# A decoder kernel: new step order and one norm in the 64-value cross-attention, new step order in the masked self-attention, extra matmuls ahead of nine stages

### Which function is being tuned?

```python
def _layernorm(x, axis=-1, eps=1e-05):
    m = jnp.mean(x, axis=axis, keepdims=True)
    v = jnp.var(x, axis=axis, keepdims=True)
    return (x - m) / jnp.sqrt(v + eps)
...
    x = x + _L2_xattn_ref(ctx_1024, mask_BxS2_bf1, _layernorm(x, axis=-1), L2_xattn_gm, L2_xattn_bm, L2_xattn_gl, L2_xattn_bl, L2_xattn_Wq, L2_xattn_Wk, L2_xattn_Wv, L2_xattn_Wo)
    x = x + _L2_ffn_ref(_layernorm(x, axis=-1), L2_ffn_gate_w, L2_ffn_w1, L2_ffn_b1, L2_ffn_w2, L2_ffn_b2)
    x = x + _L3_attn_ref(_layernorm(x, axis=-1), L3_attn_mask, L3_attn_Wq_down, L3_attn_Wkv_down, L3_attn_Wq_up, L3_attn_Wk_up, L3_attn_Wv_up, L3_attn_Wout)
```

### What was edited?

- Stage 7, `order` and the loops of ACT and DVE: the second turned block of a half-step is moved behind the values (even half-steps) or the sum (odd ones), keys are made two groups ahead at the end of odd half-steps, and the key tile has three buffers instead of two. One division in four waits until the maxima of the next half-step are done.
- Stage 7, opening: norm 9 (the stage's own) is left out; norm 10 runs on x with the variance `v(1 + eps) + eps^2` in place of `v + eps`, which gives what the two norms in a row gave. The mask is prepared while POOL works.
- Stage 9, `order_masked`: `oT`, `y` and `o_tp` are put on other half-steps, `o_tp` on the one that has no `turn`.
- Stages 1 to 6 and 8 to 10: PE runs 15 matmuls of 128x128 by 512 columns in bf16 into bank 5 after the previous stage has ended and before it turns `h`; nothing reads their result.

```diff
@@ -149,9 +149,9 @@
     consts = new("consts")
     dchain, achain, pchain = new("dve_chain"), new("act_chain"), new("pool_chain")
     norms = 15
-    ln_var = counter("ln_var", [1] * norms)
-    ln_rstd = counter("ln_rstd", [1] * norms)
-    ln_h = counter("ln_h", [1] * norms)
+    ln_var = counter("ln_var", [int(n != 9) for n in range(norms)])
+    ln_rstd = counter("ln_rstd", [int(n != 9) for n in range(norms)])
+    ln_h = counter("ln_h", [int(n != 9) for n in range(norms)])
     ln_tp = counter("ln_tp", [0 if n in (9, 14) else 2 for n in range(norms)])
     ln_hT = counter("ln_hT", [0 if n in (7, 8, 9, 10, 14) else 2 for n in range(norms)])
     x_done = counter("x_done", [1] * N_SUB)
@@ -204,7 +204,8 @@
 
         return {6: 8, 7: 6, 8: 7}.get(n, n)
 
-    def norm_vector(dve, n, src=x, dst=h, affine=None):
+    def norm_vector(dve, n, src=x, dst=h, affine=None, twice=False, meanwhile=None):
+
         for j in range(NT):
             dve.bn_stats(stats[:, j, :], src[:, j, :]).then_inc(dchain, 1)
             chained[dchain.name] = chained.get(dchain.name, 0) + 1
@@ -212,7 +213,13 @@
         for j in range(NT):
             ins = dve.bn_aggr(mv[:, j, :], stats[:, j, :])
         link(dve, dchain, ins)
-        dve.tensor_scalar(veps[:, :], mv[:, :, 1], EPS, None, ALU.add).then_inc(ln_var.sem, 1)
+        if twice:
+
+            dve.tensor_scalar(veps[:, :], mv[:, :, 1], 1.0 + EPS, EPS * EPS, ALU.mult, ALU.add).then_inc(ln_var.sem, 1)
+        else:
+            dve.tensor_scalar(veps[:, :], mv[:, :, 1], EPS, None, ALU.add).then_inc(ln_var.sem, 1)
+        if meanwhile:
+            meanwhile(dve)
         dve.wait_ge(ln_rstd.sem, ln_rstd.at(made(n), 1))
         for j in range(NT):
             ins = dve.tensor_scalar(dst[:, j, :], src[:, j, :], mv[:, j, 0:1], rstd[:, j:j + 1],
@@ -783,15 +790,15 @@
                     if v % n == 3 and last(d):
                         yield "oT", d // NQ, 0
                 else:
+                    if v % n == 1 and last(d):
+                        yield "oT", d // NQ, 0
                     if v % n == 0 and last(d - 1):
-                        yield "oT", (d - 1) // NQ, 0
-                    if v % n == 1 and last(d - 1):
                         yield "y", (d - 1) // NQ, 0
                     if 0 <= o < G:
                         yield "av", o, v % n
                     if t % n == 0 and 0 <= t // n - 1 < G:
                         yield "turn", t // n - 1, 0
-                    if v % n == 1 and 0 <= d < G:
+                    if v % n == 0 and 0 <= d < G:
                         yield "o_tp", d, 0
                 if t % n == n - 1 and t // n < G:
                     yield "split", t // n, 0
@@ -1811,7 +1818,7 @@
         qT = tmp[:, 3072:3584].rearrange("p (s q) -> p s q", s=2)
         maskb = tmp[:, 6144:6144 + B * KV // 2].bitcast(BF16).rearrange("p (b n) -> p b n", b=B)
         v = ksf[:, 0:3 * KV].rearrange("p (s t n) -> p s t n", s=3, t=KT)
-        kT = ksf[:, 3 * KV:5 * KV].rearrange("p (s n) -> p s n", s=2)
+        kT = tmp[:, 3584:3584 + 3 * KV].rearrange("p (s n) -> p s n", s=3)
         wq = ksf[:, 4096:5120]
         wk = ksf[:, 5120:6144]
         oT = ksf[:, 6144:8192].rearrange("p (r q) -> p r q", r=PR)
@@ -1842,18 +1849,21 @@
 
             yield "key", 0
             yield "val", 0
+            yield "key", 1
             for u in range(2 * LG + 3):
-                t, g = u - 1, u // 2 + 1
+                t, g = u - 1, u // 2
                 if u < 2 * LG:
                     yield "score", u
                 if 0 <= t < 2 * LG:
                     yield "turn", 2 * t
-                    yield "turn", 2 * t + 1
-                if u % 2 == 0 and g < LG:
-                    yield "key", g
-                    yield "val", g
+                if u % 2 == 0 and g + 1 < LG:
+                    yield "val", g + 1
                 if u % 2 and 0 <= (u - 3) // 2 < LG:
                     yield "sum", (u - 3) // 2
+                if 0 <= t < 2 * LG:
+                    yield "turn", 2 * t + 1
+                if u % 2 and g + 2 < LG:
+                    yield "key", g + 2
                 if u % 16 == 2 and u > 2:
                     yield "y", u // 16 - 1
 
@@ -1907,7 +1917,7 @@
                         for j in range(2):
                             rows = slice(HW * j, HW * j + HW)
                             ins = pe.matmul(bank(2 * j + lo // 512, 0, hi - lo), self.qT[rows, g % 2, k * P:(k + 1) * P],
-                                            self.kT[rows, g % 2, lo:hi], start=True, stop=True)
+                                            self.kT[rows, g % 3, lo:hi], start=True, stop=True)
                             if lo:
                                 ins.then_inc(c_s_mm.sem, 1)
                 elif what == "turn":
@@ -1947,23 +1957,33 @@
             act.wait_ge(c_mask.sem, c_mask.at(0, 1))
             self.value_scalar(act, 0)
             for u in range(2 * LG + 2):
-                t = u - 1
+                t, g = u - 1, (u - 3) // 2
                 if 0 <= t < 2 * LG:
                     self.turn_scalar(act, 2 * t)
-                    self.turn_scalar(act, 2 * t + 1)
                 if u < 2 * LG:
-                    for i in (2 * u, 2 * u + 1):
-                        act.wait_ge(c_neg.sem, c_neg.at(0, i + 1))
-                        act.activation(self.sc[:, i % 4, :], self.sc[:, i % 4, :], ACT.Exp, bias=self.neg[:, i % 4:i % 4 + 1],
-                                       accum_out=self.tot[:, i % 4:i % 4 + 1]).then_inc(c_exp.sem, 1)
-                if u % 2 and u >= 3:
-                    g = (u - 3) // 2
+                    self.exp_scalar(act, 2 * u)
+                if u % 2 == 0:
+                    if u // 2 + 1 < LG:
+                        self.value_scalar(act, u // 2 + 1)
+                    if 0 <= t < 2 * LG:
+                        self.turn_scalar(act, 2 * t + 1)
+                    if u < 2 * LG:
+                        self.exp_scalar(act, 2 * u + 1)
+                    continue
+                if g >= 0:
                     act.wait_ge(c_av.sem, c_av.at(0, g + 1))
                     if g % PR == 0 and g:
                         act.wait_ge(c_y.sem, c_y.at(0, g // PR))
                     act.copy(self.oT[:, g % PR, :], self.buffer("sum", g, 0, S)).then_inc(self.out("sum", g), 1)
-                if u % 2 == 0 and u // 2 + 1 < LG:
-                    self.value_scalar(act, u // 2 + 1)
+                if u < 2 * LG:
+                    self.exp_scalar(act, 2 * u + 1)
+                if 0 <= t < 2 * LG:
+                    self.turn_scalar(act, 2 * t + 1)
+
+        def exp_scalar(self, act, i):
+            act.wait_ge(c_neg.sem, c_neg.at(0, i + 1))
+            act.activation(self.sc[:, i % 4, :], self.sc[:, i % 4, :], ACT.Exp, bias=self.neg[:, i % 4:i % 4 + 1],
+                           accum_out=self.tot[:, i % 4:i % 4 + 1]).then_inc(c_exp.sem, 1)
 
         def value_scalar(self, act, g):
             act.wait_ge(c_val.sem, c_val.at(0, g + 1))
@@ -2011,15 +2031,10 @@
                     ins.then_inc(ln_h.sem, 1)
 
         def vector(self, dve):
-            do = lambda ins: link(dve, dchain, ins)
-            do(dve.memset(self.maskb[:, :, S2:KV], 0.0))
-            dve.tensor_scalar(self.maskb[:, :, 0:S2], self.mask_raw.rearrange("p (b n) -> p b n", b=B), 0.0, -BIG,
-                              ALU.is_equal, ALU.mult).then_inc(c_mask.sem, 1)
-            norm_vector(dve, 9)
-            dve.wait_ge(ln_h.sem, ln_h.at(9, 1))
-            norm_vector(dve, 10, src=h, affine=("L2_xattn_gl", "L2_xattn_bl"))
+            norm_vector(dve, 10, affine=("L2_xattn_gl", "L2_xattn_bl"), twice=True, meanwhile=self.mask_vector)
             dve.wait_ge(c_mask.sem, c_mask.at(0, 1))
             self.key_vector(dve, 0)
+            self.key_vector(dve, 1)
             for u in range(2 * LG + 3):
                 if u < 2 * LG:
                     for j in range(2):
@@ -2034,11 +2049,14 @@
                         dve.wait_ge(c_max.sem, c_max.at(0, i + 1))
                         dve.tensor_scalar(self.neg[:, s:s + 1], self.top[:, s:s + 1], -1.0, None,
                                           ALU.mult).then_inc(c_neg.sem, 1)
-                if u % 2 == 0 and u // 2 + 1 < LG:
-                    self.key_vector(dve, u // 2 + 1)
+                if u % 2 and u < 2 * LG:
+                    self.div_vector(dve, 2 * u - 1)
                 if u < 2 * LG:
                     self.div_vector(dve, 2 * u)
+                if u % 2 and u < 2 * LG:
                     self.div_vector(dve, 2 * u + 1)
+                if u % 2 and u // 2 + 2 < LG:
+                    self.key_vector(dve, u // 2 + 2)
                 if u % 16 == 2 and u > 2:
                     b = u // 16 - 1
                     dve.wait_ge(c_y.sem, c_y.at(0, b + 1))
@@ -2047,11 +2065,16 @@
                                       ALU.add).then_inc(self.out("y", b), 1)
             self.wait_out(dve, "y", B - 1)
 
```

(18 more changed lines are left out.)

### Where does the old version spend its time?

One profiled execution on the slowest core, in us unless ns is written; L12 is line 12 of the kernel. 1 busy time (PEld: TensorE's weight loads), 2 busy tenths in 40 slices (PEclk: granted clock), 3 DMA queues, 4 the chain that ended last, 5 costly groups with the idle time before them and its releaser, 6 DMA issues. The chain is left out here.

```text
span 1672.7 us, 25693 instructions
## 1 busy us (share of the span) xinstructions
PE 1213.7 (73%) x9078; PEld 749.8 (45%) x9113; DVE 946.6 (57%) x2510; ACT 692.2 (41%) x1299; POOL 252.1 (15%) x526
## 2 busy tenths in 40 slices
PE   3965996773954595455999999999757488579932
PEld 1332334771422494333666666666557133323311
DVE  5756764334754355655666666666431554567656
ACT  1743781222611121012665665656324144246612
POOL 1210112450000263000000000000046011011100
PEclk8986997895965597667999999999879599779965
DMA  4425110775030483000000000000156410331000
GB/s 131 145 70 132 31 64 29 247 242 128 14 107 0 154 285 121 0 1 0 1 2 1 1 1 1 2 1 1 29 183 210 107 27 3 85 78 30 2 13 13
DMA packets 77959, 112.56 MB, mean 67 GB/s; under 512 B 9881, under 2 KB 59270, under 8 KB 76982
## 3 DMA queue, kind: packets, MB, share of 16 engines
q1 hardware_dynamic: 73386, 101.81, 20.8%
q0 software_dynamic: 4448, 9.12, 1.9%
HBM read 85.79 MB, written 24.64 MB: 66 GB/s over the span
## 5 line engine op out<-in xcount | busy, mean ns | idle before, releaser
L533 DVE TENSOR_REDUCE mx<-ps 128x4 f32<-128x1024 f32 (+1 forms) x128 | 153.4, 1222 | 72.9 <-PE ps L475 68.9
L2032 DVE CUSTOM_DVE_ANT_0 wring<-ps,probs 128x768 f32<-128x768 f32 x128 | 122.6, 958 | 59.7 <-PE ps L1909 59.7
L672 PE MATMUL ps<-probs,vaug 128*32 128x256 f32 (+1 forms) x1792 | 144.0, 396 | 12.3 <-ACT probs L640 7.9
L1983 ACT COPY qs<-ps 128x768 f32<-128x768 f32 x128 | 96.4, 802 | 108.7 <-PE ps L1916 108.3
L630 ACT ACTIVATE probs<-ps 128x1024 f32<-128x1024 f32 x96 | 98.3, 1024 | 95.9 <-PE ps L508 95.9
L635 ACT ACTIVATE probs<-ps 128x512 f32<-128x512 f32 x192 | 106.2, 594 | 46.9 <-PE ps L592 44.7
L228 POOL TENSOR_TENSOR rstd<-veps,mhalf 128x8 f32<-128x8 f32 x15 | 24.8, 1652 | 643.9 <-DVE veps L215 643.9
L1957 ACT ACTIVATE wring<-wring,r 128x768 f32<-128x768 f32 x128 | 119.2, 940 | 2.9 <-DVE r L2035 2.9
L236 PE MATMUL ps<-ident,h 128*128 128x128 f32 x88 | 21.6, 426 | 117.2 <-DVE h L218 102.8
L475 PE MATMUL ps<-ks,qs 49*128 49x256 bf16 (+1 forms) x512 | 84.3, 370 | 28.1 <-DVE mx L528 12.1
L528 DVE CUSTOM_DVE_ANT_0 wring<-ps,m3x 128x512 f32<-128x512 f32 x128 | 83.3, 688 | 34.0 <-PE ps L475 23.2
(11 more groups left out here) (312 smaller groups left out, 2359.4 us busy)
## 6 DMA issues: line engine op xcount, KB each, us to landing
wring<-in_L_ffn_w SPq DMA_DIRECT2D x19, 768.0 KB, 6.5
wring<-in_L_ffn_w SPq DMA_DIRECT2D x32, 384.0 KB, 4.1
wring<-in_L_ffn_w SPq DMA_DIRECT2D x19, 514.0 KB, 4.9
qs<-scr_q SPq DMA_DIRECT2D x30, 192.0 KB
scr_k<-probs SPq DMA_DIRECT2D x42, 128.0 KB, 3.4
scr_q<-probs SPq DMA_DIRECT2D x10, 384.0 KB, 3.1
probs<-in_L_ffn_w SPq DMA_DIRECT2D x8, 384.0 KB, 4.5
probs<-in_L_ffn_w SPq DMA_DIRECT2D x4, 768.0 KB, 6.4
```

The costliest lines, as they stand in the source:

```text
L533: dve.tensor_reduce(out, src, AX.X, ALU.max, negate=True).then_inc(a_max.sem, 1)
L672: ins = pe.matmul(ps[32 * j:32 * j + 32, self.av_bank(s), q0:S], vaug[:, s % 2, kt, j, :], probs[:, s % 2, j, at:at + S - q0], start=(kt = ...
L1983: act.copy(self.pT[:, g % 2, j, :, k * P:(k + 1) * P], self.buffer("turn", i, 0, KV).rearrange("p (t n) -> p t n", n=P)).then_inc(self.out ...
L2032: dve.tensor_tensor_reduce(self.sc[:, s, :], src, self.maskb[:, u // (2 * PR), :], 1.0, -3.0e38, ALU.add, ALU.max, self.top[:, s:s + 1]).t ...
```

### What were the times without the change?

| what | value |
|---|---|
| median of 3 runs | 1678.15 us (1671.51 to 1678.73) |
| the profiled execution's own time | 1674.92 us |
| its span in the profile | 1672.7 us, 25693 instructions |
| granted TensorE clock, mean of the span | 0.838 |
| busy: PE, PEld, DVE, ACT, POOL | 1213.7, 749.8, 946.6, 692.2, 252.1 us |

### What was predicted before the run?

PE was taken to bound stage 7, busy about 96% at full clock; 12 + 8 + 6 + 12 = 38 us off 1678.15 gave about 1640 us. No range was given, only a slower case of 1703 us.

### Faster or slower?

The edit saved 2.6% of the run time.

The changed kernel takes 1633.92 us (median of 9 runs, 1631.86 to 1643.91) against 1678.91 us for the kernel before (10 runs): a ratio of 0.9741 with a 95% interval of 0.9718 to 0.9764. That ratio goes by means and makes 43.5 us of 1678.91; the two medians lie 45.0 us apart. The profiled execution of after took 1640.27 us, one of the longer ones, and that of before 1674.92 us, one of the shorter ones; so the two traces differ by only 34.6 us, and single stages of one trace are read with that in mind.

The account below looks back on a forecast made before the run.

Parts of the forecast that it names:

- stage 7, waits between steps: Stage 7, PE waiting for turned blocks to be copied out: 12 us of 16.4 us idle taken as won.
- stage 7, opening: Start of stage 7, a DVE and POOL chain PE waits for: omitted norm and hidden mask win 8 us.
- stage 9, order: Stage 9, turned outputs and copy of turned maxima put on different half-steps: 6 us of 9.3 us idle won.
- extra matmuls, nine stages: Openings of nine stages: earlier clock rise speeds turns and first projections, 1.3 us each, 12 us in all.
- That only PE's idle time can be won in stage 7: Stage 7: PE is the limit, busy about 96% at full clock; only idle time and its late start can be won.
- That a step between a turned block and the reuse of its buffer, and the third key buffer, free the waits: Stage 7: intervening steps and a third key buffer free waits of sums, keys and scores; 12 of 16.4 us won.
- That one norm and the mask leave the opening: Stage 7's opening: a 6.5 us norm goes, the 1.23 us mask and its memset move under POOL's power; 8 us.
- That stage 9 wins 6 of its 9.3 us, since the maxima on DVE remain: Stage 9, PE idle before turning outputs: separate half-steps win 6 of 9.3 us, as the maxima on DVE remain.
- That the extra matmuls make turns and first projections run at full clock, 1.3 us in each of nine stages: Nine stage openings: work filling PE's idle 7.04 us under a norm raises the clock to 2.4 earlier; 12 us.
- The strongest counter-case: Extra matmuls outlast nine norms by 1.1 us, division delays 32 groups by 0.9 us: 1703 us; no chance given.

### Why was the prediction right, and where its terms were off?

The kernel became 43.5 us faster by the ratio of the means (0.9741; its median is 1633.92 us), where 38 us (about 1640 us) had been forecast. The main cause is stage 7, the cross-attention with heads of 64 values: its changes alone gave 21.0 us (0.9875, 95% interval 0.9850 to 0.9900), and by the traces most of that is the waits between its steps (16.5 to 18.1 us). The new order of the masked self-attention on top of them took the ratio to 0.9813, another 10.4 us, and the extra matmuls to 0.9741, another 12.1 us; each of these two is a difference of two ratios that are known to about 4 us either way. No term was far off: two were too small, one a little too large.

| term | forecast | read from the traces | from timed runs |
|---|---|---|---|
| stage 7, waits between steps | 12 us | 16.5 us from first to last maximum (401.1 to 384.6); 18.1 with stage 7 alone changed | together 21.0 us |
| stage 7, opening | 8 us | 8.3 us to the turns, 7.2 us to the first maximum | |
| stage 9, order | 6 us | 8.5 us from norm to norm | 7.9 alone, 10.4 on top of stage 7 |
| extra matmuls, nine stages | 12 us | 0.9 us on the turns of each opening; about 8 us from norm to norm, summed over the nine stages (mean of two traces with them against mean of those without) | 13.9 alone, 12.1 on top of the rest |

- **That only PE's idle time can be won in stage 7.** The limit was named rightly: PE was busy 96.4% of the stage's middle and is 99.5% now, at 2.4 GHz (granted clock 1.00) in both, and DVE and ACT did have slack: 66% and 64% busy before (790 to 1190 us), where 70% and 65% had been said. The size was too small. The trace showed 16.4 us of idle time and 12 us of it were taken as won; the change won 16.5 to 18.1 us. Idle time is not the whole price of a wait: the two waits of a group showed 0.46 us of idle, while the period fell by 0.65 us (12.51 to 11.86). The rest lies in the matmuls beside the waits: before, the turns and the first key matmuls were 0.10 and 0.09 us further apart, from start to start, than their waits explain, although the profile calls PE busy. Why is not shown.
- **That a step between a turned block and the reuse of its buffer, and the third key buffer, free the waits.** Right, and only for both together, which the forecast did not say. Early keys with the turned blocks side by side gave a period of 12.71 us and 1.0012 of the time: the wait moved from the keys to the values. Split turned blocks with late keys gave 12.64 us and 1.0031: the sums were free, and the values waited 15.6 us for DVE to copy the keys. In a ring of two buffers each of the seven steps of a group waits for the one two steps ahead, so one tight pair that is left took the place of the one removed. Whether the keys could be made as early with two key buffers was not tried.
- **That one norm and the mask leave the opening.** Right: from the stage's start to its turns it was 17.5 us and is 9.2 us. The first maximum comes only 7.2 us sooner. The keys of the second group, now made ahead of the first scores, are not the reason: in both traces the scores start 1.91 us after the start of the first query matmuls and 0.15 us after the end of ACT's copy of the values, and the keys fit into that wait. The microsecond lies in the matmuls of the first values, which took 2.54 us at a granted clock of 0.51 in the trace of after and 1.47 us at 0.91 in that of before. This was read from the two traces; no run changed the norm alone.
- **That stage 9 wins 6 of its 9.3 us, since the maxima on DVE remain.** Too careful. With the order alone PE's idle time ahead of the turned outputs fell to 1.2 us and the stage by 8.5 us. DVE had itself been waiting for PE's turned outputs (18.2 us in 16 waits before, 8.1 us in 6 with the new order), which fits with almost the whole wait coming off the end. The forecast put all 9.3 us down to the copy of the turned maxima; the profile names it for 3.8 us and shows no releaser for 5.5, but with the two steps apart both went.
- **That the extra matmuls make turns and first projections run at full clock, 1.3 us in each of nine stages.** Right in sum by the timed runs (13.9 and 12.1 us for 12); the traces, which are single executions, show about 8 us. The turns took 1.94 to 1.97 us at the nine openings (at stage 10 at a granted clock of 0.50) and take 1.09 us at eight of them (1.00 at stage 10), 1.37 at stage 8 (0.75); the extra matmuls end 0.40 to 3.07 us before the turns, which start 2.2 us after DVE begins with `h` with and without them, so they hold up nothing. It is not even over the stages. Stage 4 takes 75.6 to 77.3 us from norm to norm in the six traces without the extra matmuls and 73.9 and 74.0 us in the two with them; stage 2 (119.6 to 121.4 against 120.7 and 121.1), stage 5 (118.9 to 119.9 against 119.1 and 120.3) and stage 10 (169.8 to 173.4 against 170.9 and 171.8) show nothing beside the spread of single executions. Where these lose it again is not settled by a run; in stage 10 the first scores do come 1.7 us sooner after the turns' start (18.6 us, and 20.3 in the changed kernel without the extra matmuls).
- **The strongest counter-case** was that the extra matmuls outlast the norms and that the postponed division holds up PE in each of 32 groups. Neither happened: PE waits for a division twice, 2.3 us in the first group and 0.9 us at the end of the last, and not in the groups between.

The Trainium skill, page "TensorE: Matmul & The Clock Gate", section "Wait — 56ns, not 53.3ns?", gives 426.7 and 215.7 ns from start to start for matmuls of 512 columns at the two clocks. By that, 15 of them take 6.4 or 3.2 us (an estimate from that page). The traces agree with the second: where PE's clock was still 1.0, fifteen took 3.40 us, which is 0.216 us from start to start when the 0.38 us of the last one's row is taken off; where it was 0.63 in the mean they took 5.39 us, still less than the 6.5 us of a norm.

### What carries over to other kernels?

Where an engine that is nearly always busy runs a list of steps through a ring of few buffers, look for every pair of steps that is closer than the copy-out between them, and remove all of them at once: taking away one of two gave nothing or a loss here, both together 0.65 us of 12.51 in each group. Count a wait by the distance of starts, not by the idle time that is shown: here the idle time was 0.46 us of those 0.65. Where PE idles under another engine's chain and the work behind it begins at 1.2 GHz, matmuls that nobody reads cost nothing here, as they ended before the wait did; by the timed runs they were worth about 12 us over nine openings, by the traces about 8.

### What did the runs show of the hardware that was not expected?

PE's wait of 2.3 us in the first group of stage 7 occurs in the changed kernel, in the changed kernel without its extra matmuls and in the one with stage 7 alone changed, but only in the first did the clock fall behind it. The first key matmuls after it in the changed kernel, and then in the one with stage 7 alone changed, from the timelines:

```profile
784.86 1.92 PE L1900 MATMUL ps<-probs,ks 128*128 128x512 f32 x2
```

```profile
787.70 1.02 PE L1900 MATMUL ps<-probs,ks 128*128 128x512 f32 x2
```

The granted clock from 785 to 790 us is 0.81 in the changed kernel and 1.00 in the other; the first group took 12.12 us against 10.48 in both others. In the 8.01 us ahead of the wait PE was busy 7.78 us at a granted clock of 1.00 in all three. So the same idle time behind the same work cost about 1.6 us in one of three executions and nothing in two; what decides it is not shown.
